# Sorting the first layer's tokens, masking its second causal pass on VectorE, and filling early waits with products on zeros

## The chip, the core and the metric

The kernel runs on one core of one Trainium2 chip. The metric is the device time of one execution in microseconds. TensorE does matrix products, VectorE (DVE in the rows) and ScalarE (ACT) elementwise work and reductions, GpSimd (POOL) a few additions, and SyncE (SP) issues the transfers.

## What is computed

Two transformer layers over 16 sequences of 250 tokens with 256 features; all sequences are independent except for the running expert counts of the last stage. Of the reference, cut:

```python
h = _L0_tok_ref(x, ...)                       # decaying filter over 32 tokens, 2 projections: 250 -> 251 tokens
h = h + _L0_attn_ref(_layernorm(h), ...)      # 16 heads of 16 features
h = h + _L0_ffn_ref(_layernorm(h), ...)       # 256 -> 1024 -> 256, hidden layer rounded to 8 bits
h = h + _L1_attn_ref(_layernorm(h), ...)      # softmax(-distance(q, k)), 16 heads
h = h + _L1_ffn_ref(_layernorm(h), ...)       # 8 experts, capacity 100

# in _L0_attn_ref: causal, and every fourth key is left out
m = jnp.tril(jnp.ones((T, T)))
keep_col = jnp.arange(T) % 4 != 3
att = jnp.where(m * keep_col == 0, -inf, q k^T / sqrt(16))
y = softmax(att) v
```

## The kernel before

One sequence (a batch) has T = 251 tokens, kept as two halves of P = 128. The work on a batch is cut into some 100 named stages: `f_...` for the first layer, `g_...` for the second, `tok_...` for the filter, `ff_...` for the feed-forward part, `moe`, `route` and `count` for the experts. A table `PLAN` lists for every engine the stages in the order in which it does them, each with a lag: in turn i of the loop the engine works on batch i - lag. Three turns are unrolled ahead of the loop, 13 run in it and three are unrolled behind it, so four batches are in the pipeline at once. No engine reorders its work; a stage starts when its semaphores allow it and all that stands ahead of it on its engine has been issued. Results of TensorE go to PSUM: three single banks (general stages), two pairs of banks (all score stages, by turns) and one bank (products with the values). A score stage waits until the one two places ahead of it has been read.

The stages that matter here, in the first layer:

- `f_t`, `f_q`, `f_k`, `f_w`: transpose the normalised tokens, evict them (`f_yt`, ScalarE, L637), project to queries, keys and values. Queries and keys are split in a high and a low half of 16 bits and stacked by transfers of SyncE into `f_Q`, `f_K` (L503 to L516).
- `f_a0` to `f_a5`, the first causal pass: scores with the queries in the partitions, whose maximum over the kept keys VectorE takes (L1140, L1145). The key columns are picked three of every four by `kept`; a second product adds the mask (`identb` times `mask_q`). `f_m` turns the maxima (L900), and a transfer puts them as a row into `f_Q`.
- `f_b0` to `f_b7`, the second causal pass, two heads each: scores with all 128 keys of a half in the partitions, less the maximum (L910, L912). Two more products per head add the mask `mask_k` (L911, L913). A pair of rows with a large negative number takes every fourth key away. ScalarE takes the exponential (L695) into `fpr`.
- `f_v0`, `f_v1` multiply `fpr` with the values (L800); `f_n`, `f_u`, `f_o`, `f_t2` normalise, turn back (`f_ot`), project and normalise again; `ff_a0` to `ff_a3` (L968) and `ff_b` (L978) are the feed-forward part.

In the second layer, `g_a0` to `g_a7` (L889) give squared distances whose minimum VectorE takes (L1153), `g_m` and `g_near` guard and turn these, `g_b` (L930) are the distances turned; ScalarE does logarithm (`g_b`, L711), root (`g_d`, L714) and exponential (`g_e`, L717), VectorE subtracts the nearest distance (`g_d`, L1165), whose broadcast over the partitions TensorE makes (`g_c`, L919).

At the start, TensorE waits for the filter's taps (`loaded_taps`) and the first tokens, then does the filter (L820, L823), combines two weight matrices (L749), and goes through batch 0 alone. The loads of the later weights stand in SyncE's queue behind the transfers of `f_k`.

## Time and profile before

| | us |
|---|---|
| median of 3 runs | 1085.19 (1083.42 to 1085.3) |
| the profiled execution, whole | 1082.43 |
| its span, first to last instruction | 1080.3 |
| TensorE busy | 974.1 (90%) |
| VectorE busy | 762.1 (71%) |
| ScalarE busy | 715.9 (66%) |
| GpSimd busy | 85.1 (8%) |
| mean granted TensorE clock | 0.966 |

Busy times are those of one profiled execution. Matrix products are pipelined and their ends are modelled, so TensorE's busy time contains overlaps, and the distance between the starts of two products tells more than the length of one. Each row names the engine, the line of the kernel, the tiles written and read, and the idle time before it with what ended it.

### The profile page before, as it was taken

What the parts mean: (1) busy time and instruction counts of PE and PEld (TensorE: products, weight loads), DVE (VectorE), ACT (ScalarE), POOL (GpSimd) and SP (SyncE); (2) the same over time, 40 slices, a digit from 0 to 9 for tenths busy, and PEclk for the clock granted to TensorE, in tenths of its full rate; (3) what the DMA queues carried; (4) which work ended last, traced back from release to release, by engine and by line L of the source; (5) the groups of instructions that cost most, each with busy time, mean ns of one, the idle gap of its engine ahead of it and who ended that gap; (6) DMA issues with size and microseconds to landing.
All of it is one profiled execution on the core that took longest, in us unless ns stands there. A gap on an engine that the chain in (4) does not pass through costs nothing.

```text
span 1080.3 us, 24483 instructions
## 1 busy us (share of the span) xinstructions
PE 974.1 (90%) x8540; PEld 780.0 (72%) x8540; DVE 762.1 (71%) x1697; ACT 715.9 (66%) x1201; POOL 85.1 (8%) x94
## 2 busy tenths in 40 slices
PE   4679899999999999999999999999999999987654
PEld 3457687777787787877787787877787877766422
DVE  5244767868686878868686878778686878766652
ACT  1043486777859586867869585867769595857570
POOL 3000100000101010000001010000001010100000
PEclk9699999999999999999999999999999999999975
DMA  3630402122212103022222113021222122020200
GB/s 85 178 56 8 62 4 47 35 30 48 31 36 41 31 19 58 21 30 48 30 44 34 29 33 45 19 40 39 30 48 31 34 39 35 11 32 10 31 11 10
DMA packets 45929, 40.67 MB, mean 38 GB/s; under 512 B 6674, under 2 KB 45644, under 8 KB 45900
## 3 DMA queue, kind: packets, MB, share of 16 engines
q1 hardware_dynamic: 45900, 40.30, 21.1%
q8 instruction: 17, 0.28, 0.1%
q14 instruction: 12, 0.10, 0.0%
HBM read 10.28 MB, written 4.11 MB: 13 GB/s over the span
## 4 chain that ended last, share of the span: by engine, by line
PE 75%; DVE 12%; issue 5%; ACT 4%; DMA 2%; SPq 1%; DVEq 0%; ACTq 0%
PE bank L763 11%; PE bank L968 10%; PE bank L772 10%; PE bank L800 9%; PE pair L889 4%; PE bank L781 4%; PE pair L930 3%; PE bank L978 3%; DVE g_ext L1153 3%; PE bank L986 3%; PE bank L945 3%; PE pair L877 2%; PE bank L919 2%; PE pair L910 2%; DMA xs<-in_x 2%
## 5 line engine op out<-in xcount | busy, mean ns | idle before, releaser
L1165 DVE SCALAR_TENSOR_TENSOR gpr<-gpr,bank 128x1004 f32<-128x1004 f32 x128 | 151.5, 1195 | 57.4 <-ACT gpr L714 46.2
L1153 DVE TENSOR_REDUCE g_ext<-pair 128x4 f32<-128x1004 f32 x128 | 149.5, 1190 | 5.5 <-PE pair L889 5.5
L717 ACT ACTIVATE gpr<-gpr 128x1004 f32<-128x1004 f32 x128 | 133.2, 1042 | 17.7 <-DVE gpr L1165 17.7
L711 ACT ACTIVATE gpr<-pair 128x1004 f32<-128x1004 f32 x128 | 128.8, 1006 | 20.7 <-PE pair L930 19.1
L714 ACT ACTIVATE gpr<-gpr 128x1004 f32<-128x1004 f32 x128 | 130.3, 1030 | 1.0
L968 PE MATMUL bank<-f_yt,w 128*128 128x251 f32 x512 | 123.1, 384 | 1.3 <-ACT f_yt L637 1.1
L695 ACT ACTIVATE fpr<-pair 128x748 f32<-128x748 f32 x128 | 99.1, 792 | 10.8 <-PE pair L913 10.2
L968 PEld LDWEIGHTS bank<-f_yt,w 128*128 128x128 f32 x512 | 93.3, 192 | 11.3 <-ACT f_yt L637 1.7
L889 PE MATMUL pair<-g_K,g_Q 128*128 128x251 f16 x512 | 71.8, 273 | 19.6 <-DVE g_ext L1153 16.3
L930 PE MATMUL pair<-g_Q,g_K 128*128 128x251 f16 x512 | 77.2, 274 | 6.4 <-ACT gpr L711 3.8
L733 ACT ACTIVATE h<-bank,col 128x251 fp8e4<-128x251 f32 x128 | 53.1, 467 | 34.2 <-PE bank L968 33.3
L1145 DVE TENSOR_REDUCE f_ext<-pair 128x4 f32<-128x756 f32 x64 | 60.4, 943 | 19.3 <-PE pair L878 17.9
L910 PE MATMUL pair<-f_Q,f_K 128*128 128x251 f16 x256 | 69.7, 272 | 1.7 <-ACT gpr L711 0.9
L889 PEld LDWEIGHTS pair<-g_K,g_Q 128*128 128x128 f16 x512 | 45.6, 98 | 34.0 <-DVE g_ext L1153 22.0
L800 PE MATMUL bank<-gpr,g_V 128*32 128x251 f32 (+1 forms) x1024 | 63.7, 390 | 6.8 <-ACT gpr L717 3.7
L930 PEld LDWEIGHTS pair<-g_Q,g_K 128*128 128x128 f16 x512 | 46.9, 98 | 27.3 <-ACT gpr L711 7.1
L599 POOL TENSOR_TENSOR g_hb<-g_h,row_go 128x512 f32<-128x512 f32 x16 | 20.4, 1275 | 533.0 <-DVE res L1238 533.0
L911 PE MATMUL pair<-mask_k,identb 128*128 128x128 bf16 x256 | 56.1, 219 | 0.0
L1140 DVE TENSOR_REDUCE f_ext<-pair 128x8 f32<-128x768 f32 x32 | 30.5, 953 | 36.1 <-PE pair L872 36.1
L919 PE MATMUL bank<-near,head_row 128*128 128x251 f16 x256 | 49.3, 277 | 7.3 <-DVE gpr L1165 6.8
L913 PE MATMUL pair<-mask_k,identb 128*128 128x123 bf16 x256 | 55.7, 218 | 0.0
L912 PE MATMUL pair<-f_Q,f_K 128*128 128x123 f16 x256 | 55.7, 218 | 0.0
(210 smaller groups left out, 2113.3 us busy)
## 6 DMA issues: line engine op xcount, KB each, us to landing
f_Q<-f_qh SPq DMA_DIRECT2D x32, 128.0 KB, 3.4
f_K<-f_kh SPq DMA_DIRECT2D x32, 128.0 KB, 3.8
g_Q<-g_qh SPq DMA_DIRECT2D x32, 128.0 KB, 3.5
g_K<-g_kh SPq DMA_DIRECT2D x32, 128.0 KB, 4.8
xs<-in_x SPq DMA_DIRECT2D x16, 128.0 KB
f_Q<-f_ql SPq DMA_DIRECT2D x16, 128.0 KB, 4.3
f_K<-f_kl SPq DMA_DIRECT2D x16, 128.0 KB, 4.5
g_Q<-g_ql SPq DMA_DIRECT2D x16, 128.0 KB, 5.4
```

The lines of the kernel that those rows point to most:

```text
L695: ac.activation(fpr[:, slot:slot + 2, :], sco.bank(stage)[:, :, 0:T + T1], ACT.Exp, scale=HD ** -0.5).then_inc(sf.pr.sem, 1)
L711: ac.activation(slots, sco.bank(stage)[:, :, 0:2 * T], ACT.Ln).then_inc(g_log.sem, 1)
L714: ac.activation(slots, slots, ACT.Exp, scale=0.5).then_inc(g_dist.sem, 1)
L717: ac.activation(slots, slots, ACT.Exp, scale=-1.0).then_inc(sg.pr.sem, 1)
L763: mm = pe.matmul(dst[:, n * TP:(n + 1) * TP], lhs[:, m, n * P:(n + 1) * P], rhs[:, m, :], start=(m == 0), stop=(m == 1))
L772: mm = pe.matmul(dst[:, n * TP:n * TP + T], lhs[:, m, n * P:(n + 1) * P], rhs[:, m, 0:T], start=(m == 0), stop=(m == 1))
L800: mm = pe.matmul(*args, start=(m == 0), stop=(m == 1), tile_position=(0, 32 * c), skip_group_check=True)
L889: mm = pe.matmul(sco.bank(stage)[:, k, n * T:(n + 1) * T], g.Q[:, h, n * P:(n + 1) * P], g.K[:, h, 0:T], start=True, stop=True)
L930: mm = pe.matmul(sco.bank(stage)[:, n, k * T:(k + 1) * T], g.K[:, h, n * P:(n + 1) * P], g.Q[:, h, 0:T], start=True, stop=True)
L968: mm = pe.matmul(gen.bank(stage)[:, n * TP:n * TP + T], w1[:, m, (2 * k + n) * P:(2 * k + n + 1) * P], f.yt2[:, m, 0:T], start=(m == 0), s ...
L1153: ve.tensor_reduce(g.ext[:, :, 2 * n2:2 * n2 + 2].rearrange("p k j -> p j k"), sco.bank(stage)[:, :, 0:2 * T].rearrange("p h (k t) -> p h ...
L1165: ve.scalar_tensor_tensor(t, t, CLOSEST, shift[:, None, 0:2 * T].to_broadcast([P, 2, 2 * T]), ALU.max, ALU.subtract).then_inc(g_shift.sem, 1)
```

## The change

Four things are changed together.

1. **Sorted tokens in the first layer.** The eviction of `f_t` writes the tokens of each half sorted by their place modulo 4 (0, 4, 8, ..., then 1, 5, ...), and the eviction of `f_u` undoes it. The kept keys are then the first 96 (`KEPT`) of each half. `f_a` reads runs of 96 columns, `f_b` has 96 keys in its partitions, `f_v` sums over 96. The second half is 126 tokens wide (`TS1`), both are 254 (`TS`).
2. **The mask of the second pass.** The products L911 and L913 and the rows with the large number are gone. A table `causal` (96 x 254, 1e38 where the query may see the key, 0 elsewhere) is made once, and VectorE takes the minimum of the exponentials and the table, in place, once for every `f_b`. `f_v` waits for VectorE instead of ScalarE.
3. **Transposes.** `f_m` and `g_near` use a transpose in place of a product with the identity.
4. **Products on zeros.** 30, 15 and 26 products of 128 x 512 zeros, whose results nobody reads, stand before the wait for the taps, behind the first `tok_h` and behind the first `f_k`.

`PLAN` is new as well; the cut between two turns has moved, and some stages have changed places.

The core of the diff. In its order: the constants, two lines of the table `PLAN` (VectorE's part), the tile of the exponentials, ScalarE's eviction of `f_t`, its exponential in `f_b`, then TensorE (`keep_busy` and its three places, `f_a`, the transposes, `f_b`), and VectorE's new stage.

```diff
+BUSY = (30, 15, 26)
...
-KEPT2 = (T + 1) // 4 * 3
+TS1 = 126
+TS = P + TS1
...
+HUGE = 1e38
...
-               ("g_y", 2), ("f_w", 1), ("g_d4", 3), ("g_d5", 3), ("g_q", 2), ("g_k", 2), ("g_d6", 3),
...
+               ("g_s", 2), ("g_d3", 3), ("g_y", 2), ("f_w", 1), ("f_b0", 1), ("g_d4", 3), ("f_b1", 1),
...
-        fpr = sb("fpr", [P, NPF, T + T1])
+        fpr = sb("fpr", [KEPT, NPF, TS + TS1])
...
                 if stage in ("f_t", "g_t"):
                     await_read(ac, "f_w" if layer is f else "g_w", b)
-                    evict(stage, b, layer.yt, sig.yt)
+                    if layer is g:
+                        evict(stage, b, layer.yt, sig.yt)
+                    else:
+                        await_result(ac, stage, b)
+                        ac.activation(f.yt[:].rearrange("p k (n c s) -> p (k n) s c", c=4, s=P // 4),
+                                      gen.bank(stage)[:, :].rearrange("p (k s c) -> p k s c", c=4, s=P // 4), ACT.Copy).then_inc(sf.yt.sem, 1)
...
-                    ac.activation(fpr[:, slot:slot + 2, :], sco.bank(stage)[:, :, 0:T + T1], ACT.Exp, scale=HD ** -0.5).then_inc(sf.pr.sem, 1)
+                    ac.activation(fpr[:, slot:slot + 2, :], sco.bank(stage)[0:KEPT, :, 0:TS + TS1], ACT.Exp, scale=HD ** -0.5).then_inc(f_exp.sem, 1)
...
+            def keep_busy(n):
+                for _ in range(n):
+                    pe.matmul(banks[3][:, :], spare[:, 0:P], spare[:, :], start=True, stop=True)
+            pe.wait_ge(spare_set, 1)
+            keep_busy(BUSY[0])
             pe.wait_ge(loaded_taps, 16 * N_TAPS)
...
+                    if first(b):
+                        keep_busy(BUSY[1])
                 if stage in ("f_t", "g_t"):
                     pe.wait_ge(sig.ln.sem, sig.ln.at(b))
...
+                    if stage == "f_k" and first(b):
+                        busy_after = BUSY[2]
+                    else:
+                        busy_after = 0
+                    project_tokens(stage, (wf if layer is f else wg)[stage[2]], layer.yt, TS if layer is f else T)
+                    keep_busy(busy_after)
+                    if stage == "f_k" and first(b):
+                        pe.matmul(banks[3][0:KEPT, 0:P], sorted_ident[:, 0:KEPT], mask_k[:, :], start=True, stop=True).then_inc(pre_pe, 1)
...
-                            pe.matmul(o, f.Q[0:LEAD, h, 0:P], kept(f.K[0:LEAD, h, 0:P]), start=True, stop=False, skip_group_check=True)
-                            mm = pe.matmul(o, identb[:, :], mask_q[:, :], start=False, stop=True, skip_group_check=True)
+                            pe.matmul(o, f.Q[0:LEAD, h, 0:P], f.K[0:LEAD, h, 0:KEPT], start=True, stop=False, skip_group_check=True)
+                            mm = pe.matmul(o, sorted_ident[:, :], mask_q[:, :], start=False, stop=True, skip_group_check=True)
...
-                        mm = pe.matmul(gen.bank(stage)[0:NH, n * P:(n + 1) * P], src[:, n, :], ident[:, :], start=True, stop=True)
+                        mm = pe.transpose(gen.bank(stage)[0:NH, n * P:(n + 1) * P], src[:, n, :], ident[:, :])
...
-                        pe.matmul(o[:, 0:T], f.K[:, h, 0:P], f.Q[:, h, 0:T], start=True, stop=False, skip_group_check=True)
-                        pe.matmul(o[:, 0:P], identb[:, :], mask_k[:, :], start=False, stop=True, skip_group_check=True)
-                        pe.matmul(o[:, T:T + T1], f.K[:, h, P:TP], f.Q[:, h, P:T], start=True, stop=False, skip_group_check=True)
-                        mm = pe.matmul(o[:, T:T + T1], identb[:, :], mask_k[:, 0:T1], start=False, stop=True, skip_group_check=True)
+                        o = sco.bank(stage)[0:KEPT, k, :]
+                        pe.matmul(o[:, 0:TS1], f.K[:, h, P:P + KEPT], f.Q[:, h, P:TS], start=True, stop=True)
+                        mm = pe.matmul(o[:, TS1:TS1 + TS], f.K[:, h, 0:KEPT], f.Q[:, h, 0:TS], start=True, stop=True)
...
+            ve.memset(spare[:], 0.0).then_inc(spare_set, 1)
...
+                if stage.startswith("f_b"):
+                    n2 = int(stage[3:])
+                    if n2 == 0 and first(b):
+                        ve.wait_ge(pre_pe, 3)
+                        step(ve.tensor_copy(causal[:, 0:TS1], banks[3][0:KEPT, 0:TS1]))
+                        step(ve.tensor_copy(causal[:, TS1:TS], banks[3][0:KEPT, 0:P]))
+                        settle()
+                    t = fpr[:, 2 * n2 % NPF:2 * n2 % NPF + 2, 0:TS]
+                    ve.wait_ge(f_exp.sem, f_exp.at(b, n2 + 1))
+                    ve.tensor_tensor(t, t, causal[:, None, :].to_broadcast([KEPT, 2, TS]), ALU.min).then_inc(sf.pr.sem, 1)
```

Three places of the queues. TensorE, the first `f_b` of a turn, before:

```order
492 L763 MATMUL bank<-wf_v,f_yt 128x256 [waits f_negmax,f_yt_ready]
...
496 L910 MATMUL pair<-f_Q,f_K 128x251 [waits g_log]
497 L911 MATMUL pair<-mask_k,identb 128x128
498 L912 MATMUL pair<-f_Q,f_K 128x123
499 L913 MATMUL pair<-mask_k,identb 128x123
```

and now (`L943` and `L944` are the two products of a head of `f_b`, `L787` is `f_w`, `L805` is `g_t`):

```order
440 L787 MATMUL bank<-wf_v,f_yt 128x256 [waits f_negmax,f_yt_ready]
...
443 L943 MATMUL pair<-f_Q,f_K 96x126 [waits f_ext,f_max_row]
444 L944 MATMUL pair<-f_Q,f_K 96x254
...
448 L943 MATMUL pair<-f_Q,f_K 96x126 [waits g_log]
...
453 L805 MATMUL bank<-ident,g_y 128x128 [waits sT_ready]
```

Two of a head's four products are gone, and the product of the second half comes first. (`L763` was `f_w`, `L910` to `L913` a head of `f_b`.)

VectorE, from the first layer's `f_y` to the first of `g_rs` and behind, before:

```order
206 L1080 TENSOR_SCALAR f_y<-f_h,f_mean_var,f_inverse 128x256 [waits f_ln]
...
209 L1123 TENSOR_TENSOR g_V<-bank,row_gv 128x16x16 [waits g_pv_ready]
...
212 L1173 RECIPROCAL g_rs<-bank 128x16 [waits g_n0_full,g_u_full]
...
214 L1175 TENSOR_TENSOR g_o<-bank,g_rs 128x256 [waits g_rs_ready]
...
216 L1153 TENSOR_REDUCE g_ext<-pair 128x2x2 [waits g_a_full]
...
218 L1153 TENSOR_REDUCE g_ext<-pair 128x2x2 [waits g_a_full]
219 L1173 RECIPROCAL g_rs<-bank 128x16 [waits g_n1_full]
```

and now (`causal` is the table, `f_exponentials` counts ScalarE's exponentials):

```order
231 L1112 TENSOR_SCALAR f_y<-f_h,f_mean_var,f_inverse 128x256 [waits f_ln]
...
234 L1198 TENSOR_TENSOR fpr<-fpr,causal 96x2x254 [waits f_exponentials]
...
236 L1198 TENSOR_TENSOR fpr<-fpr,causal 96x2x254 [waits f_exponentials]
...
238 L1156 TENSOR_TENSOR g_V<-bank,row_gv 128x16x16 [waits g_pv_ready]
...
241 L1198 TENSOR_TENSOR fpr<-fpr,causal 96x2x254 [waits f_exponentials]
...
243 L1216 RECIPROCAL g_rs<-bank 128x16 [waits g_n0_full,g_u_full]
...
245 L1218 TENSOR_TENSOR g_o<-bank,g_rs 128x256 [waits g_rs_ready]
```

Three minima have come between `f_y` and `g_rs`. Of the other five, four stand around `g_ql` and `g_kl` and one directly ahead of `f_y`. Both `g_n` stages now precede the first reduction of `g_ext`.

VectorE, from the expert products (`z`) to the maxima of `f_a0`, before:

```order
274 L1203 TENSOR_TENSOR z<-bank,row_be 128x256 [waits moe_full]
275 L1204 COPY lg<-bank 128x8
...
277 L1208 TENSOR_REDUCE s_mx<-lg 128x2 [waits z_ready]
...
279 L1210 TENSOR_TENSOR r_dif<-lg,s_mx 128x16 [waits routing]
280 L1211 TENSOR_TENSOR r_eq<-lg,s_mx 128x16
...
282 L1213 TENSOR_TENSOR r_code<-r_eq,rank_e 128x16 [waits routing]
...
284 L1215 TENSOR_REDUCE s_cmx<-r_code 128x2 [waits routing]
...
286 L1217 TENSOR_TENSOR oh<-r_code,s_cmx 128x16 [waits routing]
287 L1140 TENSOR_REDUCE f_ext<-pair 128x8 [waits f_a_full,f_m_full]
```

and now:

```order
303 L1246 TENSOR_TENSOR z<-bank,row_be 128x256 [waits moe_full]
304 L1247 COPY lg<-bank 128x8
305 L1173 TENSOR_REDUCE f_ext<-pair 128x8 [waits f_a_full,f_m_full]
306 L1201 TENSOR_SCALAR g_ext<-g_ext 128x32 [waits g_ext]
...
308 L1251 TENSOR_REDUCE s_mx<-lg 128x2 [waits z_ready]
...
310 L1253 TENSOR_TENSOR r_dif<-lg,s_mx 128x16 [waits routing]
311 L1254 TENSOR_TENSOR r_eq<-lg,s_mx 128x16
...
313 L1256 TENSOR_TENSOR r_code<-r_eq,rank_e 128x16 [waits routing]
```

The first maximum of `f_a` (L1173, L1140 before) now stands ahead of `g_m` and the routing.

## Rows read from the trace of the kernel before

**Rows 1.** GpSimd over time: start us, us, engine line op, tiles; one per turn

```profile
151.31 1.28 POOL L595 TENSOR_TENSOR f_hb<-f_h,row_fo 128x512 f32<-128x512 f32 x1 [39.78 <-DVE g_h L1199]
...
932.69 1.28 POOL L595 TENSOR_TENSOR f_hb<-f_h,row_fo 128x512 f32<-128x512 f32 x1 [8.15 <-DVE g_h L1199]
```

**Rows 2.** busy time in one turn (x instructions), granted clock, DMA share, GB/s

```profile
511.50:571.62 60.12, 58.62 (x536) 47.65 (x535) 46.61 (x105) 44.49 (x75) 4.75 (x4) 1.00 0.21 35
```

**Rows 3.** chain of waits in that turn: start us, us, what

```profile
516.47 0.11 PE pair L910
516.58 0.06 PE pair L911
516.63 0.06 PE pair L912
516.69 0.05 PE pair L913
...
557.29 0.06 PE pair L871
557.35 0.04 PE pair L872
...
558.11 0.54 PE bank L900 x4
...
559.04 0.11 PE pair L877
```

**Rows 4.** VectorE over that turn: start us, us, what, in brackets idle before

```profile
522.14 0.87 DVE L1117 SCALAR_TENSOR_TENSOR g_ql<-bank,col,g_qh 128x251 f16<-128x251 f32 x2 [3.32 <-ACT g_qh L629]
...
533.27 0.73 DVE L1080 TENSOR_SCALAR f_y<-f_h,f_mean_var,f_inverse 128x256 f32<-128x256 f32 x2
...
535.42 0.26 DVE L1173 RECIPROCAL g_rs<-bank 128x16 f32<-128x16 f32 x1 [0.20 <-PE bank L945]
...
558.22 0.96 DVE L1140 TENSOR_REDUCE f_ext<-pair 128x8 f32<-128x768 f32 x1 [1.41 <-PE pair L872]
559.54 0.95 DVE L1145 TENSOR_REDUCE f_ext<-pair 128x4 f32<-128x756 f32 x1 [0.36 <-PE pair L878]
...
570.50 0.69 DVE L1196 TENSOR_TENSOR ffo<-bank,b2q 128x512 f16<-128x512 f32 x1 [0.58 <-PE bank L978]
```

**Rows 5.** ScalarE over that turn, columns as in rows 4

```profile
515.33 1.47 ACT L695 ACTIVATE fpr<-pair 128x748 f32<-128x748 f32 x2
...
532.13 0.28 ACT L619 ACTIVATE f_inverse<-f_mean_var,epsc 128x2 f32<-128x2 f32 x1
...
545.48 0.60 ACT L637 ACTIVATE f_ot<-bank 128x512 f32<-128x512 f32 x1
```

**Rows 6.** TensorE over that turn, columns as in rows 4

```profile
547.35 1.91 PE L763 MATMUL bank<-wf_o,f_ot 128*128 128x256 f32 x8
...
552.33 0.60 PE L889 MATMUL pair<-g_K,g_Q 128*128 128x251 f16 x4 [0.94 <-DVE g_ext L1153]
```

**Rows 7.** groups by line and shape, whole span: count, busy us, mean ns

```profile
L1032 DVE TENSOR_REDUCE heads_of<-ident 128x8 f32<-128x128 f32 x2 | 0.7, 378 | 0.0
```

**Rows 8.** chain of waits in the first turns: start us, us, what

```profile
10.53 0.87 PE bank L820 x2
...
12.78 3.42 PE pair L749 x8
...
24.92 6.11 PE bank L772 x16
...
50.48 3.42 PE bank L763 x8
```

**Rows 9.** waits of the whole span: us in total, times, longest us

```profile
PE bank L781 <- DVE f_y L1080: 9.7, 4, 4.0
...
PE pair L871 <- DMA f_K<-f_kl: 7.7, 1, 7.7
```

**Rows 10.** the first turns in stretches of 4 us, columns as in rows 2

```profile
24.00:28.00 4.00, 3.16 (x9) 2.54 (x9) 0.00 (x0) 0.60 (x1) 0.00 (x0) 0.50 0.00 0
```

89 lines of the change are left out of this document (45 added, 44 removed), and 41 rows, old and new, of the table PLAN.

## The prediction

> **What bounds the kernel now.** I read the views in this order. First, the time of one turn: GpSimd does the same addition once per batch, at 151.31 us and, 13 turns of the loop later, at 932.69 us [rows 1], so a turn takes 781.4 / 13 = 60.1 us and the loop makes up 781 of the 1080.3 us. The other 299 us fill the pipeline before it and drain it behind it. Second, one turn: TensorE is busy for 58.6 of 60.1 us, VectorE for 46.6, ScalarE for 44.5, at a granted clock of 1.00 [rows 2]. So TensorE is the bound, but its modelled ends hide small holes; the chain of waits, whose pieces run from start to start, is the better price list for it [rows 3]. Third, the order within the turn. In its first third (ScalarE's first exponential of the first layer at 515.33 to VectorE's first g_rs at 535.42, 20.1 us) ScalarE is nearly never idle and VectorE has holes such as the 3.32 us before g_ql [rows 4, 5]. In the remaining 40.0 us VectorE works almost without a hole, and TensorE waits for it (0.94 us before L889) [rows 6]. Two engines, then, stand close behind TensorE, each in a part of its own. Fourth, the clock: full through the loop, with half-clock stretches at both ends [rows 2, 10].
>
> **What goes from TensorE, per batch.** Second causal pass (f_b): a head costs 0.11 + 0.06 + 0.06 + 0.05 us, and L911 and L913, the products that add the mask, go: 16 x 0.11 = 1.76 us [rows 3]. First pass (f_a): a product of 96 picked columns (three of every four) costs 0.06 and one of 96 adjacent ones 0.04; one of 189 picked ones 0.11, no less than one of 251 adjacent ones (L910, 0.11). Picked columns are thus streamed at the price of those between them. Sorted, they lie in runs of 96: 16 x 0.015 + 16 x 0.026 = 0.66 us, less 0.02 for masks of 96 columns where there were 93. f_m and g_near: four instructions in 0.54 us [rows 3], of which I count 0.44 as streaming; a transpose issues half of them: 2 x 0.22 = 0.44. Projections of 254 instead of 251 columns give back 0.06. Sum: 1.76 + 0.64 + 0.44 - 0.06 = 2.8 us of a turn.
>
> Here a rule of the Trainium skill is weighed. The row above has short products, each with its own weight load, follow each other every 0.055 us. TensorE: Matmul & The Clock Gate (section Back-to-back issue gap) puts such a stream at about 81 ns for 128 columns. By that page, an estimate, the removed products would be worth 32 x 0.081 = 2.6 us instead of 1.76. The trace disagrees with it here, and the sum goes by the trace.
>
> **What VectorE gets.** Eight minima per batch, each 96 x 508 elements of fp32. Nearest row: L1196, 512 elements in 0.69 us [rows 4]. I take 0.65 from start to start (0.59 to 0.69): 5.2 us more, to about 52 busy in a turn. That is still under TensorE's, so the question is only where they stand. The first four stand before and behind g_q and g_k, in front of a wait of 3.32 us, and are covered; if that cover were gone they would cost 2.6 us. The last three stand behind f_y: f_b5, f_b6, g_V, f_b7, and only then g_rs. VectorE's queue behind them holds the whole second part, TensorE's f_v1 waits for the last, and TensorE's g_a products wait for reductions queued behind.
>
> Walk it from ScalarE's first exponential (0.0). Today ScalarE does tok_h's f_inverse at 532.13, that is at 16.8 [rows 5], f_y starts at 17.9, and g_rs stands at 20.1 [rows 4]. The new order puts tok_h ahead of f_b5, so f_y comes one exponential (0.7) and the holes behind it earlier: about 17.0 to 17.6. Then three minima (1.95) and g_V (0.7): g_rs at 20.2. So VectorE's second part starts where it does now; **TensorE's 1.76 us in the first third buys nothing by itself**, it pays for the minima. The gain must come from the second part, 40.0 us now. There, VectorE's holes are 1.41 (before f_a0's reduction, since TensorE did ff_a0 first), 0.36 and 0.58 (before ff_b) [rows 4]. The new plan puts f_a0 and f_a1 in front of ff_a0 and the routing behind f_a0's reduction, and TensorE reaches ff_b about 1 us sooner (f_a and the transposes). I count 1.41 + 0.36 + 0.5 of the 0.58 as gone, so a turn of 20.2 + 40.0 - 2.3 = **57.9 us**, 2.2 less, x 13 = **28.9 us**. Bounds: TensorE's whole 2.8 (36 us) and nothing (0).
>
> **ScalarE.** Exponentials of 760 instead of 748 elements: 0.1 us per turn. Both permuted evictions (f_yt, f_ot) now write with a stride. The nearest row for a stride, L1032 on VectorE, takes 378 ns for 128 elements [rows 7]: at worst 2.95 ns an element, 1.5 us for 512 against 0.6 now. f_ot ends at 546.08 and its reader starts at 547.35 [rows 5, 6]: 1.27 us of cover, against 0.9. I take zero. The reads of f_q and f_k lie far behind f_yt.
>
> **Before the loop.** TensorE works at half clock in its first products: L749 takes 3.42 us for 8, f_q and f_k 6.11 for 16 and f_w 3.42 for 8 [rows 8], at a granted 0.50 [rows 10]. At full clock each takes half: 1.7, 3.4 and 1.7. The products on zeros fill waits: 30 ahead of the first real product at 10.53 [rows 8], 15 in the wait for f_y (up to 4.0 us), 26 in the wait for the stacked rows (7.7 us) [rows 9]. At full clock one costs 512 / 2.4 GHz = 0.21 us, at half 0.43. If the first dozen run at half, the 30 take 9 us from about 2 us on: just in time or half a microsecond late. Saved: 1.7 + 1.1 (the token filter L820 and L823 before it, 2.25 us from 10.53 to 12.78) - 0.5 - 0.5 for VectorE's own start, so 1.8; f_q and f_k 2.7; the second batch's filter and f_w (50.48) 2.6 if the clock holds until then. Everything between moves with them, since the loads are queued behind f_k. Against that, two more batches of minima in stages where VectorE has room. Sum -7.5 (from -3 to -11). **Behind the loop** one batch of the first layer remains and the second layer's chain, which gains only the transposes and the moved shifts: -1.5 (-4 to +3).
>
> **Sum.** Profiled execution 1082.4 - 28.9 - 7.5 - 1.5 = 1044.5; the median of the runs is 2.8 above the profiled execution: **1047 us**.
>
> **The rivals.**
> *TensorE stays the bound alone* (18%). If the minima all fall in holes, a turn is 60.1 - 2.8 = 57.3: 36.4 less, 1040 us. For it: VectorE has 13.5 idle us in a turn. Against: they are in the first third, and what stands behind the minima is the full part.
> *The second part keeps its length* (12%). If VectorE's holes move instead of closing, a turn stays 60.2, and only the ends gain: 1085 - 9 = 1076.
> *The zeros do not raise the clock, or come too late* (8%). At half clock 30 products take 12.8 us and end near 14.7, 4 us late; 15 take 6.4 against a wait of 4; 26 take 11.1 against 7.7: about 10 us on the path in place of 7.5 saved. 1047 + 17.5 = 1065.
> *The strided writes are dear* (7%). At 2.4 us each, f_ot is 0.5 us later than its cover and ScalarE, full in the first third, is 1.8 longer: about 1 us a turn, 1063. SBUF — State Buffer of the Trainium skill (section Door 1: The DMA port swizzle) says that accesses which leave a 16-byte line each time pay a penalty, and both writes do. By this rule the case is real; no row here has such a write on ScalarE.
> *Slower* (7%). One mechanism: the minima wait in VectorE's queue for ScalarE. At f_b5 to f_b7 the exponential comes last, VectorE stands still behind it, and the 2.1 us of the three come on top of the 20.1, while the second part stays at 40.0. A turn is 62.3, 28 us more in the loop, less 9 at the ends: 1104. It decides from the point where the late minima cost over 0.7 us more per turn than the second part gives back.
> *Forecast* (48%): 1047.
>
> **Numbers.** Forecast, TensorE alone, clock and writes hold 81%: from 1033 (TensorE alone, with the ends at their best) to 1068. A measurement of this kernel can tell about 0.2% (2 us) from no change. Only the edge of the 1076 case reaches there: same 2%, slower 7%, faster 91%.
>
> **What would show it.** GpSimd's f_hb every 57.9 us; the minima at 0.6 to 0.7 us; VectorE's g_rs about 20 us behind the first exponential; no hole of 1.4 before f_a0's reduction; TensorE's idle time before L889's successors grown or equal; f_q and f_k in 3.4 us at a clock of 1.00; a head of f_b in 0.165 us. Wrong it would be if VectorE shows long idle time before the minima (released by ScalarE), if f_v waits for them, or if the zeros' products run past 11 us.

## The result and the profile after

| | before | after |
|---|---|---|
| median of the runs | 1084.31 us (1080.79 to 1085.3, 4 runs) | 1072.49 us (1063.61 to 1074.18, 4 runs) |
| profiled execution, its span | 1082.43, 1080.3 us | 1072.54, 1070.7 us |
| granted clock, mean of the span | 0.966 | 0.962 |
| third f_hb (end of the front) | 151.31 | 157.71 |
| a turn of the loop | 60.1 | 59.1 |
| from the last f_hb of the loop to the end | 147.6 | 145.0 |

The changed kernel is faster by 1.2%, at a ratio of 0.988 (95% interval 0.985 to 0.991), where the forecast had 3.5%, and 1072 lies outside the range. GpSimd's additions, the marks of [rows 1], in the kernel after:

```profile
157.71 1.28 POOL L599 TENSOR_TENSOR f_hb<-f_h,row_fo 128x512 f32<-128x512 f32 x1 [44.22 <-DVE g_h L1242]
...
925.70 1.28 POOL L599 TENSOR_TENSOR f_hb<-f_h,row_fo 128x512 f32<-128x512 f32 x1 [8.73 <-DVE g_h L1242]
```

(925.70 - 157.71) / 13 = 59.08 us a turn. The loop gave 13.4 us where 28.9 were forecast; the front, forecast at -7.5, became 6.4 longer; the part behind the loop gave 2.6 where 1.5 were forecast. On the span that is -9.6 against -37.9. The loop's number is firm. The two at the ends are those of single executions, and move from one to the next by as much as they differ here: in a second execution of the changed kernel the part behind the loop took 147.8 us, as long as before.

One turn after, in the columns of [rows 2]:

```profile
512.33:571.41 59.08, 55.86 (x499) 45.49 (x498) 51.04 (x113) 45.16 (x76) 5.05 (x5) 1.00 0.22 36
```

TensorE is busy for 55.9 us where it was 58.6, so the 2.8 us of work did go. VectorE has 51.0 instead of 46.6, near the 52 expected. What the sum missed is what the engines wait for. TensorE's waits in that turn, first its wait for g_y before the change, then three after it:

```profile
515.60 0.66 PE L781 MATMUL bank<-ident,g_y 128*128 128x128 f32 x4 [0.15 <-DVE g_y L1080]
```

```profile
515.97 0.65 PE L805 MATMUL bank<-ident,g_y 128*128 128x128 f32 x4 [1.45 <-DVE g_y L1112]
...
534.51 0.60 PE L922 MATMUL pair<-g_K,g_Q 128*128 128x251 f16 x4 [0.31 <-DMA g_K<-nl_]
...
552.89 0.60 PE L961 MATMUL pair<-g_Q,g_K 128*128 128x251 f16 x4 [1.22 <-DVE g_ext L1186]
```

Before, the transposes of g_y waited 0.15 us. They now wait 1.45, since the products in front of them have become shorter and g_y has not come earlier. Before g_b3 (L961) TensorE waits 1.22 us for a reduction; in [rows 6] it waited 0.94 us for one, before g_a7. VectorE in the same turn, to be laid beside [rows 4]:

```profile
532.31 0.74 DVE L1112 TENSOR_SCALAR f_y<-f_h,f_mean_var,f_inverse 128x256 f32<-128x256 f32 x2
532.96 1.27 DVE L1198 TENSOR_TENSOR fpr<-fpr,causal 96x508 f32<-96x508 f32 x2
534.15 0.74 DVE L1156 TENSOR_TENSOR g_V<-bank,row_gv 128x256 f32<-128x256 f32 x2
534.82 0.68 DVE L1198 TENSOR_TENSOR fpr<-fpr,causal 96x508 f32<-96x508 f32 x1
535.65 0.26 DVE L1216 RECIPROCAL g_rs<-bank 128x16 f32<-128x16 f32 x1 [0.16 <-PE bank L976]
...
549.87 0.68 DVE L1233 TENSOR_TENSOR f_hb<-bank,f_hb 128x512 f32<-128x512 f32 x1
...
552.75 0.41 DVE L1246 TENSOR_TENSOR z<-bank,row_be 128x256 f32<-128x256 f32 x1
...
553.72 0.74 DVE L1112 TENSOR_SCALAR f_y<-f_hb,f_mean_var,f_inverse 128x256 f32<-128x256 f32 x2
...
564.14 0.96 DVE L1173 TENSOR_REDUCE f_ext<-pair 128x8 f32<-128x768 f32 x1 [1.14 <-PE pair L905]
...
569.82 0.69 DVE L1239 TENSOR_TENSOR ffo<-bank,b2q 128x512 f16<-128x512 f32 x1 [0.67 <-PE bank L1009]
```

The hole of 1.41 us before the reduction of f_a0 is gone. A new one of 1.14 us stands before that of f_a3, and the one before ffo is 0.67 instead of 0.58. (A hole of 0.48 us before the reduction of f_a5 has closed.) TensorE's shortened products, one head of f_b (start to start 0.10 + 0.06; 0.05 + 0.11 where they stream undisturbed), then a pair of each form of f_a with its mask:

```profile
533.23 0.26 PE L943 MATMUL pair<-f_Q,f_K 128*96 128x126 f16 x1
533.33 0.27 PE L944 MATMUL pair<-f_Q,f_K 128*96 128x254 f16 x1
533.43 0.22 PE L943 MATMUL pair<-f_Q,f_K 128*96 128x126 f16 x1
...
555.72 0.21 PE L904 MATMUL pair<-f_K,f_Q 96*128 96x96 f16 x1
555.76 0.21 PE L905 MATMUL pair<-mask_q,sorted_ident 128*128 128x96 bf16 x1
555.81 0.25 PE L910 MATMUL pair<-f_K,f_Q 96*128 96x192 f16 x1
555.89 0.21 PE L911 MATMUL pair<-mask_q,sorted_ident 128*128 128x96 bf16 x1
555.94 0.25 PE L910 MATMUL pair<-f_K,f_Q 96*128 96x192 f16 x1
```

The groups by line and shape show the size of a minimum and of the two strided evictions (count, busy us, mean ns):

```profile
L1198 DVE TENSOR_TENSOR fpr<-fpr,causal 96x508 f32<-96x508 f32 x128 | 85.2, 676 | 2.1 <-ACT fpr L705 1.8
...
L658 ACT ACTIVATE f_yt<-bank 128x512 f32<-128x512 f32 x16 | 17.5, 1092 | 2.3 <-PE bank L805 2.2
L736 ACT ACTIVATE f_ot<-bank 128x512 f32<-128x512 f32 x16 | 17.5, 1091 | 0.3 <-PE bank L805 0.2
```

**A ring of marks** tells where a turn lost and won, on VectorE, start to start. f_y' is that of the feed-forward (f_z), f_y that of the token mixing (tok_h). The sum of a row is one turn, in us. It was read in the same way for every kernel below.

| kernel | g_rs to f_hb | f_hb to f_y' | f_y' to ffo | ffo to g_y | g_y to f_y | f_y to g_rs | turn |
|---|---|---|---|---|---|---|---|
| before | 13.88 | 3.47 | 17.73 | 4.35 | 18.54 | 2.15 | 60.12 |
| after | 14.22 | 3.85 | 16.10 | 4.35 | 17.20 | 3.36 | 59.08 |
| turned only | 13.88 | 3.47 | 17.30 | 4.36 | 18.54 | 2.15 | 59.70 |
| old order | 13.88 | 3.47 | 16.80 | 4.36 | 18.06 | 3.11 | 59.68 |
| no minima | 14.22 | 3.87 | 16.10 | 4.36 | 17.05 | 3.31 | 58.91 |
| plain evictions | 13.87 | 3.87 | 16.10 | 4.36 | 17.19 | 3.36 | 58.75 |
| g_n0 first | 14.13 | 3.87 | 16.10 | 4.36 | 17.21 | 3.10 | 58.77 |
| g_n0 first, no minima | 14.65 | 3.87 | 16.10 | 4.36 | 17.03 | 2.46 | 58.47 |
| moe1 ahead | 14.22 | 3.87 | 16.02 | 4.36 | 17.20 | 3.36 | 59.03 |
| moe1 ahead, z late | 14.22 | 3.46 | 16.32 | 4.35 | 17.22 | 3.35 | 58.92 |

From before to after, two steps win 3.0 us together (1.63 and 1.34), three lose 0.34 + 0.38 + 1.21 = 1.93, and ffo to g_y, a chain of statistics, stays as it was.

**The front.** Columns as in [rows 10]:

```profile
24.00:28.00 4.00, 4.00 (x14) 3.14 (x13) 0.84 (x2) 0.84 (x2) 0.00 (x0) 0.66 0.00 0
...
60.00:64.00 4.00, 2.86 (x35) 1.47 (x33) 1.40 (x3) 1.41 (x2) 0.00 (x0) 0.60 0.00 0
64.00:68.00 4.00, 3.17 (x17) 2.41 (x12) 1.71 (x5) 0.59 (x1) 0.00 (x0) 0.50 0.00 0
...
120.00:124.00 4.00, 3.65 (x32) 2.18 (x36) 2.31 (x2) 0.00 (x0) 0.00 (x0) 0.50 0.00 0
```

The last number but two is the granted clock; where it lies between 0.50 and 1.00, TensorE had 1.2 GHz for a part of the stretch and 2.4 for the rest. The kernel before had 1.00 in the last three of these stretches. I sum what is missing to 1.00 over the 40 stretches of 4 us up to 160 us and call it the clock lost: 15.4 us before, 22.2 after. The chain of waits in the front, beside [rows 8] (L773 was L749, L796 was L772, L787 was L763):

```profile
12.12 1.99 PE pair L773 x8
...
22.81 5.37 PE bank L796 x16
...
47.97 3.10 PE bank L787 x8
```

The eight products that combine the weights (L773) take 1.99 in place of 3.42 us and start 0.66 earlier. f_q and f_k take 5.37 us instead of 6.11, far from the 3.4 forecast, since the clock fell from 2.4 to 1.2 GHz while they ran (a mean of 0.66 in the stretch from 24 us). The filter and f_w of the second batch (3.10 against 3.42) ran at half clock again.

### The profile page after: what moved, and what is told of

It reads as the page before. It is cut to its first block, busy times and chain, and to the rows that moved or that the text cites. A ratio compares the mean times of both kernels' runs of the same rounds, so it can differ in the third digit from the quotient of the medians.

```text
span 1070.7 us, 23759 instructions
## 1 busy us (share of the span) xinstructions
PE 951.3 (89%) x8036; PEld 753.2 (70%) x8036; DVE 834.0 (78%) x1828; ACT 728.5 (68%) x1201; POOL 88.5 (8%) x92
## 4 chain that ended last, share of the span: by engine, by line
PE 61%; DVE 15%; issue 8%; ACT 6%; DMA 5%; SPq 3%; DVEq 0%; ACTq 0%
PE bank L999 11%; PE bank L796 8%; PE bank L824 8%; PE bank L787 6%; PE pair L961 4%; PE pair L922 4%; DVE g_ext L1186 4%; DMA g_K<-nl_ 3%; PE bank L1009 3%; PE bank L805 3%; PE bank L976 3%; PE bank L950 2%; PE pair L910 2%; SPq L536 2%; PE bank L1017 2%
## 5 line engine op out<-in xcount | busy, mean ns | idle before, releaser
L705 ACT ACTIVATE fpr<-pair 96x760 f32<-96x760 f32 x128 | 97.1, 797 | 8.0 <-PE pair L944 7.8
L961 PE MATMUL pair<-g_Q,g_K 128*128 128x251 f16 x512 | 74.8, 274 | 20.3 <-DVE g_ext L1186 20.0
L922 PE MATMUL pair<-g_K,g_Q 128*128 128x251 f16 x512 | 77.7, 276 | 14.0 <-DMA g_K<-nl_ 11.0
L1198 DVE TENSOR_TENSOR fpr<-fpr,causal 96x508 f32<-96x508 f32 x128 | 85.2, 676 | 2.1 <-ACT fpr L705 1.8
L961 PEld LDWEIGHTS pair<-g_Q,g_K 128*128 128x128 f16 x512 | 44.6, 98 | 45.4 <-DVE g_ext L1186 29.6
L824 PE MATMUL bank<-gpr,g_V 128*32 128x251 f32 (+1 forms) x1024 | 64.5, 393 | 7.4 <-ACT gpr L728 5.6
L922 PEld LDWEIGHTS pair<-g_K,g_Q 128*128 128x128 f16 x512 | 48.6, 99 | 26.6 <-DMA g_K<-nl_ 7.7
L1178 DVE TENSOR_REDUCE f_ext<-pair 128x4 f32<-128x768 f32 x64 | 61.0, 953 | 5.0 <-PE pair L911 4.6
L1173 DVE TENSOR_REDUCE f_ext<-pair 128x8 f32<-128x768 f32 x32 | 30.6, 957 | 35.8 <-PE pair L905 34.5
L824 PEld LDWEIGHTS bank<-gpr,g_V 128*32 128x32 f32 (+1 forms) x1024 | 31.9, 113 | 32.8 <-issue 12.0
L944 PE MATMUL pair<-f_Q,f_K 128*96 128x254 f16 x256 | 53.8, 272 | 0.0
L943 PE MATMUL pair<-f_Q,f_K 128*96 128x126 f16 x256 | 48.7, 221 | 4.3 <-ACT fpr L705 2.2
```

Source lines behind the costliest of these rows:

```text
L705: ac.activation(fpr[:, slot:slot + 2, :], sco.bank(stage)[0:KEPT, :, 0:TS + TS1], ACT.Exp, scale=HD ** -0.5).then_inc(f_exp.sem, 1)
L824: mm = pe.matmul(*args, start=(m == 0), stop=(m == 1), tile_position=(0, 32 * c), skip_group_check=True)
L922: mm = pe.matmul(sco.bank(stage)[:, k, n * T:(n + 1) * T], g.Q[:, h, n * P:(n + 1) * P], g.K[:, h, 0:T], start=True, stop=True)
L961: mm = pe.matmul(sco.bank(stage)[:, n, k * T:(k + 1) * T], g.K[:, h, n * P:(n + 1) * P], g.Q[:, h, 0:T], start=True, stop=True)
L1198: ve.tensor_tensor(t, t, causal[:, None, :].to_broadcast([KEPT, 2, TS]), ALU.min).then_inc(sf.pr.sem, 1)
```

## The experiments

Diffs are against the changed kernel, unless the text says otherwise. All kernels named in one paragraph were compared with runs of the kernel before on the same chip, and their ratio is to it.

**1. The zeros in front left out.**

```diff
-BUSY = (30, 15, 26)
+BUSY = (0, 0, 0)
```

> The changed kernel without its products on zeros (30, 15 and 26 become 0). Theory (the zeros pay at the front, and the half-clock stretches at 60 to 72 us, 120 to 126 and 138 to 143 have causes of their own): the first eight token products at half clock again (3.4 us in place of 1.99), GpSimd's first f_hb back at about 20.0 us from 17.92, the third one at 159 to 161 us, a turn unchanged at 59.1 us, the time 1074 to 1077 us. Rival (what the zeros take early is paid back by a lower clock later): the third f_hb at 151 to 154 us and the time 1065 to 1069 us.

1073.34 us (nine runs, 1068.26 to 1078.13), ratio 0.991 (0.988 to 0.993). The first f_hb is at 19.30 in place of 17.92, but the third is at 152.66, not at 159 to 161, with 18.8 us of clock lost in place of 22.2. The turn is unchanged at 59.1. The front fits the rival, and the time neither, though it is nearer to the theory's 1074: the 1.4 us that the zeros win at the start have gone by the third mark, and all in all the zeros have no effect that these runs can tell from nothing (1073.34 us without them, 1072.49 with them, within what the runs scatter).

**2. The minima left out.** TensorE waits for the exponentials themselves.

```diff
-                    pe.wait_ge(sig.pr.sem, sig.pr.at(b, 4 * n4 + 4))
+                    pr = f_exp if layer is f else sig.pr
+                    pe.wait_ge(pr.sem, pr.at(b, 4 * n4 + 4))
...
-                    ve.wait_ge(f_exp.sem, f_exp.at(b, n2 + 1))
-                    ve.tensor_tensor(t, t, causal[:, None, :].to_broadcast([KEPT, 2, TS]), ALU.min).then_inc(sf.pr.sem, 1)
```

> The changed kernel in which VectorE leaves out the eight minima of each batch, so that the future keys are not masked in the second causal pass (nor is the table copied out of its bank); TensorE waits for ScalarE's exponentials instead. Theory (the three minima between f_y and g_rs stand on the path): a turn falls from 59.1 to between 57.2 and 57.6 us and the time to 1046 to 1052 us. Rival (the minima lie in holes, and the turn's length comes from TensorE's waits for g_y and for g_a6's reduction): a turn at 58.8 or above, the time at 1066 or above.

A turn takes 58.91 us: the rival's number, though not its time. Eight minima, 5.4 us of VectorE's busy time, are worth 0.17 us of a turn. VectorE behind f_y, without them:

```profile
519.08 0.74 DVE L1113 TENSOR_SCALAR f_y<-f_h,f_mean_var,f_inverse 128x256 f32<-128x256 f32 x2
520.76 0.76 DVE L1157 TENSOR_TENSOR g_V<-bank,row_gv 128x256 f32<-128x256 f32 x2 [0.94 <-ACT g_pv L712]
522.40 0.26 DVE L1216 RECIPROCAL g_rs<-bank 128x16 f32<-128x16 f32 x1 [0.89 <-PE bank L977]
```

Where the three minima stood, it waits 0.94 us for ScalarE's g_pv and 0.89 for TensorE's products (g_n0). The median is 1060.63 (0.981, 0.978 to 0.985), lower than 13 x 0.17 = 2.2 us would make it. Much of the rest stands in the front, which ends at 145.78 in the profiled execution, with 12.0 us of clock lost; what such a number is worth is told behind the experiments.

**3. Evictions in plain order** (the tokens are not sorted where they should be, nor sorted back).

```diff
-                        ac.activation(f.yt[:].rearrange("p k (n c s) -> p (k n) s c", c=4, s=P // 4),
-                                      gen.bank(stage)[:, :].rearrange("p (k s c) -> p k s c", c=4, s=P // 4), ACT.Copy).then_inc(sf.yt.sem, 1)
+                        ac.activation(f.yt[:].rearrange("p k t -> p (k t)"), gen.bank(stage)[:, :], ACT.Copy).then_inc(sf.yt.sem, 1)
```

(and f_ot in the same way)

> The changed kernel with f_yt and f_ot copied in plain order, so that the tokens are not sorted where they should be. Theory (the stride costs ScalarE 0.5 us each, of which f_ot's is on the path and f_yt's pushes what ScalarE has to do in a full first third): both copies at 0.60 us, a turn 0.5 to 1.0 us shorter, the time 1059 to 1066 us. Rival (ScalarE's holes cover both): copies at 0.60 us, a turn at 59.0 to 59.2, the time within 2 us of 1072.5.

The copies fall from 1.09 to 0.59 us, and the turn from 59.08 to 58.75; all of it lies between g_rs and f_hb (14.22 to 13.87), where f_ot stands on the path. f_yt's has cover. So the stride costs 0.33 us of a turn, 4.3 us in the loop, where the expectation had 0.5 to 1.0. Of the expectation, the copies came out and the turn did not. Median 1062.66 (0.983, 0.980 to 0.987), 10 us under the changed kernel; what the loop leaves unexplained stands for the most part in the front, which ended at 148.96 with 13.7 us of clock lost.

**4. The new code in the old order**, with the eight f_b stages put between the same neighbours on VectorE.

> The changed kernel's code run in the order of the kernel before, with only the eight f_b stages added to VectorE at the places that they have now among their neighbours. Theory (the new order closes VectorE's hole before f_a0's reduction and is worth about 1 us a turn, the rest of the change hardly anything): a turn of 59.8 to 60.3 us, the time 1080 to 1086. Rival (the edits give the turn its 1 us, and the new order costs the 6 us before the loop): a turn of 59.0 to 59.3, the third f_hb at 149 to 153 us, the time 1064 to 1070 us.

A turn of 59.68 us, median 1077.78 (0.995, 0.994 to 0.997). Neither theory had this: in the old order the edits are worth 0.44 us of a turn, and the new order another 0.60. The front ends at 149.00, with 13.6 us of clock lost.

**5. The transposes alone, in the kernel before.**

```diff
-                        mm = pe.matmul(gen.bank(stage)[0:NH, n * P:(n + 1) * P], src[:, n, :], ident[:, :], start=True, stop=True)
+                        mm = pe.transpose(gen.bank(stage)[0:NH, n * P:(n + 1) * P], src[:, n, :], ident[:, :])
```

> The kernel before with one part of the change: the maxima f_ext and the distances near are turned by transposes instead of products with the identity. Theory (0.54 us for four instructions become 0.22 + 0.22 for two pairs, on TensorE, where f_m stands in the stretch that TensorE sets and g_near in one set by VectorE): a turn of 59.8 to 60.0 us in place of 60.12, the time 1.5 to 5 us below the kernel before. Rival (both stand in cover): a turn of 60.1 us and the same time within 1 us.

A turn of (925.64 - 149.69) / 13 = 59.69 us:

```profile
149.69 1.27 POOL L595 TENSOR_TENSOR f_hb<-f_h,row_fo 128x512 f32<-128x512 f32 x1 [39.35 <-DVE g_h L1199]
...
925.64 1.28 POOL L595 TENSOR_TENSOR f_hb<-f_h,row_fo 128x512 f32<-128x512 f32 x1 [8.20 <-DVE g_h L1199]
```

Median 1074.71 (0.993, 0.991 to 0.995). The gain of a turn is 0.42 us, and the ring shows that it is g_near's alone (f_y' to ffo). It is more than either expectation had, in the turn and in the time. This one line does in a turn what all the edits together do in the old order (59.68): there the masks, the sorting and the minima shortened f_y' to ffo by a further 0.50 us and g_y to f_y by 0.48, and lengthened f_y to g_rs by 0.96. In the old order, then, they paid nothing in a turn. What the new order would be worth with the transposes alone was not run, so the 0.60 us of the order can't be divided between the order itself and what it lets the masks give.

**6. More zeros in front**, 34, 15 and 38, and 59 further ones in seven waits of turns 1 and 2 (75 more in all). A stage writes them into the bank that it then overwrites:

```diff
+                if (turn, stage) in FILL:
+                    pool = gen if stage in GENERAL else val if stage in VALUES else sco
+                    bank_free(pool, turn, stage, it)
+                    dst = pool.bank(stage)[:, 0, :] if pool is sco else pool.bank(stage)[:, :]
+                    for _ in range(FILL[turn, stage]):
+                        pe.matmul(dst, spare[:, 0:P], spare[:, :], start=True, stop=True)
```

> The changed kernel with more products on zeros before the loop: 34, 15 and 38 in place of 30, 15 and 26, and 59 further ones in seven waits of the first three turns (before f_v1, f_n0, f_t2 and f_a0 of the first turn with a second batch, and before f_b0, g_a0 and g_b3 of the next), each into the bank that the stage itself then overwrites. Theory (the clock falls where TensorE has just waited, and stays up where it has not): granted clock at 1.00 for most of 36 to 76 and 116 to 144 us, under 10 us of clock lost before 160 us in place of 22.2, the third f_hb at 145 to 149 us in place of 157.7, the time 1060 to 1065 us. Rival (the chip takes back what busy work it is given, as the kernel without zeros, that was no slower, lets one think): half-clock stretches as long as now, at other places, the third f_hb at 153 us or later, the time at 1069 or above.

The clock lost fell to 6.9 us as expected, but the third f_hb came at 150.85 and the time at 1067.65 (0.985, 0.982 to 0.988), between the two theories. A clock that is up does not make the front shorter than 149 by itself: that is reached with 13.7 us lost, too. What sets it then, VectorE or the loads, was not separated.

**7. Zeros behind the loop**, 90 in eight waits, by the same lines.

> The changed kernel with 90 more products on zeros behind the loop, in eight waits of the last three turns (before g_t, g_sq, g_a0, g_near, g_v0, g_v1, g_t2 and count of the second layer), into the bank that the stage itself then overwrites. Theory (the clock falls where TensorE has waited): clock lost behind 920 us under 7 us in place of 21, from the last f_hb of the loop to the end 139 to 142 us in place of 145.0, the time 1066 to 1070. Rival (the tail is a chain through VectorE and ScalarE, and the zeros overrun short waits): 144 to 149 us, the time 1071 to 1076.

1062.04 us (0.980, 0.976 to 0.984), better than expected: the tail, from the last f_hb of the loop to the end, takes 137.8 us in place of 145.0. Four executions with the tail of the changed kernel (both of that kernel, the one without zeros, the one with more in front) took 145.0, 147.8, 149.1 and 148.3 us, with 18.1 to 26.1 us of clock lost, so 7.2 is the least that the zeros gave beside any of them. The granted clock from 920 us to the end, without and with these zeros, is 0.88 and 0.96 (18.1 and 5.6 us lost):

```profile
920.00:1070.70 150.70, 101.97 (x770) 71.40 (x768) 90.82 (x202) 90.09 (x134) 8.59 (x7) 0.88 0.11 17
```

```profile
920.00:1059.70 139.70, 109.19 (x823) 72.15 (x827) 87.18 (x198) 87.28 (x131) 8.57 (x7) 0.96 0.12 18
```

TensorE in the tail, first without these zeros, then with them:

```profile
1043.59 3.57 PE L824 MATMUL bank<-gpr,g_V 128*32 128x251 f32 x32 [5.58 <-ACT gpr L728]
...
1059.29 3.89 PE L1017 MATMUL bank<-weg,g_yt 128*128 128x264 f32 x8 [0.75 <-ACT g_yt L641]
```

```profile
1030.97 5.13 PE L845 MATMUL bank<-spare 128*128 128x512 bf16 x23
1036.52 1.91 PE L825 MATMUL bank<-gpr,g_V 128*32 128x251 f32 x32 [0.43 <-ACT gpr L729]
...
1050.13 2.05 PE L1024 MATMUL bank<-weg,g_yt 128*128 128x264 f32 x8 [0.75 <-ACT g_yt L642]
```

The trace has 23 of the 24 zeros in the wait of 5.58 us, and the value products behind them take 1.91 us instead of 3.57; those of the experts 2.05 instead of 3.89. Both groups stand in the chain that ends last (3.57 us of L824 and 3.89 of L1017 in the changed kernel), so the halves count.

**8. Both stalls of the turn attacked by the order**: ff_a3 and ff_b earlier on TensorE, g_y ahead of g_d3 and g_d2 behind g_s on VectorE, moe1 ahead of g_b3. Beside it, moe1 ahead of g_b3 alone. Of the diff, the first of the moves:

```diff
-("f_a3", 1), ("f_a4", 1), ("g_c1", 3), ("ff_a3", 2), ("f_a5", 1), ("g_b5", 3), ("g_c2", 3), ("ff_b", 2),
+("f_a3", 1), ("ff_a3", 2), ("f_a4", 1), ("g_c1", 3), ("f_a5", 1), ("ff_b", 2), ("g_b5", 3), ("g_c2", 3),
```

> The changed kernel with three things moved in its order: on TensorE ff_a3 ahead of f_a4, and ff_b ahead of g_b5 and g_c2; on VectorE g_d2 behind g_s and g_d3 behind g_y; on TensorE moe1 ahead of g_b3. Theory (TensorE's two waits of each turn, 1.45 us for g_y and 1.22 us for g_ext, stand on the path, in place of the work that went from in front of them): a turn of 57.6 to 58.3 us in place of 59.1, the time 1055 to 1063 us. Rival (VectorE's own queue sets the turn, and TensorE waits elsewhere instead): a turn at 58.9 or above.

> The changed kernel with moe1 ahead of g_b3 on TensorE, and nothing else moved. Theory (the 1.22 us before g_b3 is real and 0.6 us of work fits in it, with nothing late behind): a turn of 58.4 to 58.7 us. Rival (VectorE's reduction of g_a7 then comes later by as much): a turn of 59.0 to 59.2 us.

The large one is a failure, worse than its rival: 1103.54 us (1.018), slower than the kernel before, with turns of 60.6 to 62.0. The wait for g_y has gone, and TensorE and ScalarE wait elsewhere:

```profile
525.80 0.39 PE L950 MATMUL bank<-near,head_row 128*128 128x251 f16 x2 [1.85 <-DVE gpr L1208]
```

```profile
522.21 1.01 ACT L722 ACTIVATE gpr<-pair 128x1004 f32<-128x1004 f32 x1 [2.77 <-PE pair L961]
```

The small one turned 1.22 us before g_b3 into 0.33 there and 0.60 before f_y''s transposes, and the turn went from 59.08 to 59.03: the rival (one execution, 1062.85 us). What the busiest engine waits is not what a turn gains when the wait goes: here it waited for the next value instead.

**9. g_n0 ahead of g_a0 on TensorE.**

```diff
-("f_t", 0), ("g_a0", 2), ("g_n0", 3), ("g_n1", 3),
+("f_t", 0), ("g_n0", 3), ("g_a0", 2), ("g_n1", 3),
```

> The changed kernel with g_n0 ahead of g_a0 on TensorE, as in the kernel before; VectorE's order stays. Theory (g_rs, 20.7 us behind ScalarE's first exponential with the minima and 20.5 without, waits for g_n0, which stands behind a product that waits for the DMA of g_nl): g_rs 20.2 to 20.5 us behind the first exponential, since the last minimum then comes last, and a turn of 58.6 to 58.9 us. Rival (the minima alone fill that stretch): g_rs at 20.7, a turn of 59.0 to 59.2 us.

58.77 us a turn, and g_rs 20.49 us behind the first exponential, as the theory had both. g_rs now starts where the last minimum ends its queue, with no wait:

```profile
522.23 0.73 DVE L1112 TENSOR_SCALAR f_y<-f_h,f_mean_var,f_inverse 128x256 f32<-128x256 f32 x2
...
524.74 0.67 DVE L1198 TENSOR_TENSOR fpr<-fpr,causal 96x508 f32<-96x508 f32 x1
525.34 0.24 DVE L1216 RECIPROCAL g_rs<-bank 128x16 f32<-128x16 f32 x1
```

The single execution took 1058.89 us, 13 less than the changed kernel, of which the loop explains 4 and the front, which ended at 148.75 with 13.6 us of clock lost, 9.

**10. z and lg behind f_y'**, with moe1 ahead of g_b3.

```diff
-("g_a6", 2), ("moe0", 3), ("f_z", 1), ("g_a7", 2), ("moe1", 3)
+("g_a6", 2), ("f_z", 1), ("moe0", 3), ("g_a7", 2), ("moe1", 3)
```

> The changed kernel with moe1 ahead of g_b3 on TensorE, and on VectorE z and lg of moe0 behind f_y of f_z. Theory (with moe1 moved, TensorE waits 0.60 us for that f_y, and so does everything to ff_b; z and lg in front of it cost 0.4): f_y 0.4 us earlier, a turn of 58.5 to 58.7 us. Rival (the stretch behind is set by VectorE's reductions): a turn of 58.9 to 59.1 us.

f_y' comes 0.41 us earlier, but f_y' to ffo takes 0.30 of it back: 58.92, the rival's number. One execution, 1069.85 us.

**11. Both fills and moe1.**

> The changed kernel with moe1 ahead of g_b3 and the products on zeros of both earlier fills, before and behind the loop. Theory (their effects add up): clock lost under 8 us before 160 us and under 7 us behind 920 us, a turn at 59.0 us, the time 1053 to 1058 us. Rival (the chip gives only so much full clock in all, so that one fill's gain is lost again at the other end): 1062 us or above.

1062.33 us (0.980, 0.976 to 0.984), mean clock 0.987: the rival's time, but by another way than its own, since no clock was lost again at the other end. The fills do what they should to the clock (6.8 us lost before 160 us, 7.0 behind 920), and their times don't add: 1062.04 with the zeros behind alone. The third f_hb stands at 150.51 here, no better than in kernels without the further zeros in front (148.75 at best), and the tail takes 141.7.

**12. g_n0 first and no minima.**

> The changed kernel with g_n0 ahead of g_a0 on TensorE and without VectorE's eight minima (future keys are not masked in the second causal pass). Theory (the three late minima cost what lies between f_y and g_rs, hidden so far under the wait for g_n0): from f_y to g_rs 2.1 to 2.4 us in place of 3.10 with the minima, a turn 0.7 to 1.0 us under 58.77, so 57.8 to 58.1 us. Rival (another wait stands right behind): 2.9 to 3.1 us and a turn of 58.6 us or more.

```profile
146.27 1.27 POOL L599 TENSOR_TENSOR f_hb<-f_h,row_fo 128x512 f32<-128x512 f32 x1 [39.93 <-DVE g_h L1242]
...
906.27 1.27 POOL L599 TENSOR_TENSOR f_hb<-f_h,row_fo 128x512 f32<-128x512 f32 x1 [8.74 <-DVE g_h L1242]
```

(906.27 - 146.27) / 13 = 58.46 us a turn. f_y to g_rs fell by 0.64, to 2.46, and 0.52 of it came back between g_rs and f_hb, where VectorE now stands before the second g_rs and before g_hb. Taken away together with the wait behind them, the minima are worth 0.31 us of a turn (one execution, 1052.79 us); neither expectation held. They are nearly free in this order.

**13. The changed kernel again, four executions.**

> The changed kernel once more, unaltered. Theory (the length before the loop follows the clock lost there, about one for one, and that differs from run to run with no edit): times spread over 1062 to 1075 us along the run's mean clock, and if the profiled execution has lost 13 to 15 us of clock before 160 us, its third f_hb stands at 148 to 150 us. Rival (the change makes the prologue longer whatever the clock does): the third f_hb at 155 us or later, and no run under 1068 us.

1071.5 us (1069.41 to 1075.23), ratio 0.988 (0.985 to 0.991), the profiled one with 22.2 us of clock lost and the third f_hb at 157.57: the same as the first time. Over the eight runs of both series, time follows the mean clock roughly: 1075.23 us at 0.955, 1072.25 at 0.958, 1069.41 at 0.961, and 1063.61 at 0.970, but also 1072.54 at 0.962. Both profiled executions had the same front, and both marks of the rival came out in this series (157.57 us, no run under 1068), so taken alone it speaks for the rival; the section behind the experiments decides against it.

**14. The version that the runs point to**: g_n0 first, moe1 ahead, z late, and the 90 zeros behind the loop.

> The changed kernel with moe1 ahead of g_b3 and g_n0 ahead of g_a0 on TensorE, z and lg of moe0 behind f_y of f_z on VectorE, and the 90 products on zeros behind the loop. Theory (the gains add): a turn of 58.5 to 58.65 us, the tail 137 to 140 us, the time 1050 to 1056 us. Rival (the two moves share one path, so that only one of them counts): a turn of 58.75 us, the time 1056 to 1060 us.

**1055.35 us** (1051.79 to 1060.93, five runs), ratio 0.975 (0.971 to 0.978): 2.5% faster than before, and faster than the changed kernel. Turn, tail and time came out as the theory had them. Its turn is 58.60, its tail 139.0, its clock lost behind 920 us 6.5. The front ended at 150.30 in the profiled execution.

**15. Zeros behind the loop in the kernel before**, 59 in six of its own waits.

> The kernel before with 59 products on zeros behind the loop, in its own waits before g_t, g_sq, g_v0, g_v1, g_t2 and count. Theory (the gain of the zeros there has nothing to do with the change): the tail 140 to 142 us in place of 147.6, the time 1074 to 1078 us. Rival (the tail of the kernel before is set by VectorE and ScalarE, whose waits the zeros then overrun): 1081 us or more.

1080.03 us (0.997, 0.995 to 0.998). The clock lost behind 920 us fell from 22.4 to 11.0, the tail from 147.6 to 145.9. Neither expectation held for the tail. The value products of this tail fell too, from 3.2 to 1.91 us a group, as in the changed kernel, and yet the tail lost 1.7 us, less than the tail of the changed kernel moves from one execution to the next. The times, over 10 and 15 runs, say that the zeros help without the change too, by 0.3%. What sets that tail stays open.

## Why the front did not become shorter

Five of the kernels above (zeros behind the loop, moe1 ahead, g_n0 first, z late, the best version) differ from the changed one only in stages behind the third f_hb. Up to that mark they execute its instructions in its order, on every engine. Their profiled executions, beside the two of the changed kernel, and two of the kernel before, which share their front too:

| kernel | clock lost up to 160 us | third f_hb |
|---|---|---|
| g_n0 first | 13.6 | 148.75 |
| moe1 ahead | 13.7 | 149.05 |
| the best version | 15.4 | 150.30 |
| moe1 ahead, z late | 17.0 | 154.30 |
| zeros behind the loop | 18.8 | 153.68 |
| after | 22.2 | 157.71 |
| after, again | 22.2 | 157.57 |
| before, zeros behind | 13.6 | 150.14 |
| before | 15.4 | 151.31 |

One front of instructions takes from 148.8 to 157.7 us, and between these two it follows the clock lost almost one for one (8.6 us lost, 9.0 us longer); the executions between them lie up to 2 us off that line. Nothing of the program is left to explain the spread. Nor do late loads explain it: up to VectorE's first f_y (20 us) the fronts of g_n0 first and of the kernel after stand within 0.3 us of each other, and the lead of the former then grows for the most part around stretches in which the latter had 1.2 GHz and it had not, to 1.6 us at f_ql (27 us), 3.3 at f_rs (67 us) and 8.7 at the next f_rs (128 us). The line doesn't go on below 13.6: with more zeros in front, experiments 6 and 11 lost 6.9 and 6.8 us of clock, and their marks stand at 150.85 and 150.51.

At equal clock lost the new front is 1.0 to 1.4 us shorter than the old one (148.8 against 150.1; 150.3 against 151.3), less than the scatter about the line: about 1 us is what the change gives there, in place of 7.5, and it is hardly told from nothing. In the best of these fronts, g_n0 first, f_q and f_k did run at 2.4 GHz (3.68 us), and the second batch's f_w ended at 48.98 in place of 53.90 us, 4.9 us early. The mark came only 2.6 us before that of the kernel before. So even where the clock held at first, half of the gain had gone by the mark; behind f_w this front had 6.8 us of clock lost, the kernel before 3.4. The four stretches shown above for the kernel after, in the kernel with moe1 ahead:

```profile
24.00:28.00 4.00, 4.00 (x20) 2.93 (x19) 0.99 (x3) 1.67 (x4) 0.00 (x0) 1.00 0.11 27
...
60.00:64.00 4.00, 3.21 (x40) 2.46 (x40) 0.48 (x3) 0.70 (x2) 0.00 (x0) 0.76 0.00 0
64.00:68.00 4.00, 3.88 (x19) 3.20 (x18) 2.83 (x9) 1.05 (x3) 0.00 (x0) 0.82 0.00 0
...
120.00:124.00 4.00, 4.00 (x25) 3.43 (x24) 2.99 (x4) 2.71 (x5) 0.00 (x0) 1.00 0.07 16
```

From 24 to 28 us the one had 2.4 GHz throughout, the other 0.66 in the mean, and they differ at 60 and 120 us too. What decides it between executions stays open, and so does whether the zeros in front make the bad case more frequent. Both profiled executions of the kernel after had it; of its eight runs one took under 1069 us, but a run's time shows its front only roughly, as the tail scatters by up to 4 us too.

## Why the prediction was wrong, point by point

- **The work that goes from TensorE** (2.8 us a turn): right. Busy time fell by 2.76. A head of f_b takes 0.165 us, the products of f_a 0.09 and 0.13 with their masks, and the pairs of transposes 0.22.
- **The minima**: right in size (0.68 busy, 0.60 from start to start), and they do not become the bound. The reason was not quite mine. I let the masks' 1.76 us pay for three minima on the path; in fact, without them, g_rs waits for g_n0 and g_V for ScalarE (0.89 and 0.94 us), and the minima fill these waits: 0.17 us of a turn, 0.31 with the wait moved too.
- **The first third buys nothing**: right in that, but it was to end at 20.2 us and ended at 20.72 (535.65 - 514.93). f_y came at 17.4, as forecast; behind it the walk counted three minima and g_V, 2.65 us, and left out f_y itself, 0.65 (532.31 to 532.96). From ffo to g_rs, the stretch that holds this third, 25.04 us became 24.91. The exponential that I measured from moved 0.77 us against both ends, so a third that starts there grew while the rest shrank. A mark that moves itself was a poor zero.
- **The second part, 40.0 - 2.3**: this is the step that failed in the loop. By the prediction's own marks it took 59.08 - 20.72 = 38.36 us in place of 37.7. By the fixed ones: all of its holes lie before ffo, and from g_rs to ffo 35.08 us became 34.17, 0.91 less in place of 2.27. Behind f_y' the gain was 1.63. A hole of 1.14 us opened before f_a3's reduction in place of the 1.41 closed; the new order had put f_a3 behind other products of TensorE, and I had counted the closed hole only. Ahead of f_y' 0.72 us was lost: 0.34 to the stride of f_ot, and 0.38 to z and lg, which the new order puts in front of f_y'.
- **The strided writes counted at nothing**: the cost was 0.50 us each, and 0.33 of a turn. My cover of 1.27 us for f_ot was the time to its reader on TensorE in the old timing, and did not ask whether the chain behind it (f_o, f_hb, f_y') could spare them; with the plain copy f_hb comes 0.35 us earlier. The rival that priced them gave 1 us a turn; a third of that is real. The SBUF — State Buffer page of the Trainium skill (section Door 1: The DMA port swizzle) names a penalty for accesses that leave a 16-byte line each time; the direction agrees with the rows, 1.09 us against 0.60 for 512 elements.
- **The front, -7.5**: this is the other step that failed, in size and sign, +6.4. (Its terms, 1.8, 2.7 and 2.6, add up to 7.1.) Three terms assumed a clock of 1.00 for stretches that the zeros precede. The 30 zeros ended at 10.35 us, in time, and the next products ran at full clock; but f_q, f_k and f_w did not, or not for long, and new half-clock stretches came behind them, which the same instructions in other executions didn't have. That is 9 of the 13.9 us. The other 5 were missing in the best execution of that front, too: the sum had 7.1 us saved by the end of the second batch's f_w and carried them on to the end of the front; 4.9 were saved there (that f_w ran at 1.2 GHz again for a part), and 2.6 were left at the mark. The bound from -3 to -11 had no case in which the clock falls elsewhere.
- **Behind the loop, -1.5**: -2.6, within its bounds, which says little: the second execution of the changed kernel had +0.2 there (147.8 against 147.6).
- **The rivals**: the second part keeping its length gave 1076, near the measured time by luck: it had a turn of 60.2 and 9 us less at the ends, and the runs had 59.1 and nearly 4 us more. Its mechanism (holes move instead of closing) is half of what happened in the loop. The one that came out in the front, zeros that do not bring the clock, had 8% and was priced at full overrun, which did not happen.

By the sum on the span, 15.5 us of the miss are the loop's, 13.9 the front's, and -1.1 the tail's.

## What to carry to other kernels

Where several engines stand within a few per cent of the bound, work that is removed from the busiest one is worth what is left of it after the next wait. Choose fixed marks around the loop, and ask for each stretch which value it waits for next, before a closed hole is counted; one-line edits of the order (g_n0 first) can be worth as much as whole passes removed. A time that rests on the clock before and behind a loop needs a range of its own, and zeros in long waits of a tail on the path are cheap to try: they took 7.2 us off the tail of the changed kernel, and 1.7 off that of the kernel before.

## What the chip showed that I had not expected

- The same instructions in the same order had a mean granted clock of 1.00 or of 0.66 from 24 to 28 us, from execution to execution, and the 150 us in front of the loop were up to 9.0 us longer for it.
- 75 zeros more in front cut the clock lost from 22.2 to 6.9 us and the time by 5 us; 90 behind the loop cut it from 18.1 to 5.6 and the time by 10 us, 7.2 of which its tail shows.
- ScalarE's copy of 512 fp32 elements on 128 partitions takes 1.09 us when it writes them 32 elements apart (f_yt, four at a time) and the same when it writes them 4 apart (f_ot), against 0.60 in plain order.
